# Attention with keys in two halves and seven-product weighted sums, for pairs of query tiles

## The diff under test

Query tiles are taken in pairs and keys in halves of 2048. Per batch there are two phases: each projects V for its half (16 tiles: 8 directly, 8 as block products) and runs all 16 pairs against it. The weighted sum of a pair is seven block products of 8 matmuls each, over sums of the weights (`p_sums`, 4 per pair on VectorE) and of V (`vt_sums`, 4 per phase); the results are put together by five additions on VectorE and two copies on ScalarE. Each half's weights are normalized before the product, by a second exponential of the same scores. The first half's output goes to HBM in float32 (`o1h`), is read back in the second, scaled on ScalarE and added on GpSimd. Half of x is stored to HBM in bfloat16 (`xbh`), as SBUF now holds less of it at a time. The special handling of the last three tiles goes.

```diff
# TensorE: weighted sum of a pair
             def attend(E_):
-                if E_ > 0:
-                    e.wait_ge(o_ev, E_ * 2)
-                for h in range(2):
-                    for q in range(4):
-                        if h == 0:
-                            e.wait_ge(pt_ld[q], 16 * (E_ + 1))
-                        for c in range(q * 8, q * 8 + 8):
-                            mm = e.matmul(ps[:, 4 + h, :], PT[:, c, :],
-                                          VP[:, c, h * TBW:(h + 1) * TBW],
-                                          start=(c == 0), stop=(c == NST - 1))
-                        mm.then_inc(pv_mm, 1)
...
+                e.wait_ge(pt_ld[0], 16 * (E_ + 1))
+                e.wait_ge(o_ac, 2 * E_)
+                product(4, P11, V11, True, False)
+                e.wait_ge(ps_dv, 4 * E_ + 2)
+                e.wait_ge(vt_dv, 4 * (ph + 1))
+                e.wait_ge(o_dv, 5 * E_)
+                product(5, R2, TV2, True, False)
+                last = E_ % NP == NP - 1
+                e.wait_ge(s_ev, 4 * (E_ + (1 if last else 2)))
+                product(2, R1, TV1, True, False)
+                e.wait_ge(pt_ld[1], 16 * (E_ + 1))
+                e.wait_ge(o_ac, 2 * E_ + 1)
+                product(4, P12, V21, False, True)
+                e.wait_ge(ps_dv, 4 * E_ + 3)
+                e.wait_ge(o_dv, 5 * E_ + 1)
+                product(5, R3, TV3, False, False)
+                e.wait_ge(ps_dv, 4 * E_ + 4)
+                e.wait_ge(o_dv, 5 * E_ + 2)
+                product(2, R4, V22, False, True)
+                e.wait_ge(o_dv, 5 * E_ + 3)
+                product(5, P22, TV4, False, True)
# TensorE: order in a phase (hf is the key half)
+                        scores(G, 0)
+                        if hf == 1 and G >= G0 + 3:
+                            ffn(G - 3, 0)
+                        scores(G, 1)
+                        if hf == 1 and G >= G0 + 3:
+                            ffn(G - 3, 1)
+                        if G > G0:
+                            attend(G - 1)
# VectorE: sums of the weights, additions of the products
+            def p_sums(E_):
+                for i in (3, 2, 0, 1):
+                    e.wait_ge(pt_ld[i], 16 * (E_ + 1))
+                e.tensor_tensor(out=R1, in0=P21, in1=P22, op=ADD).then_inc(ps_dv, 1)
+                e.wait_ge(ps_dv, 4 * E_ + 1)
+                e.tensor_tensor(out=R2, in0=R1, in1=P11, op=SUB).then_inc(ps_dv, 1)
+                e.tensor_tensor(out=R3, in0=P11, in1=P21, op=SUB).then_inc(ps_dv, 1)
+                e.wait_ge(ps_dv, 4 * E_ + 2)
+                e.tensor_tensor(out=R4, in0=P12, in1=R2, op=SUB).then_inc(ps_dv, 1)
+            def attend_out(E_, k):
+                if k == 0:
+                    e.wait_ge(pv_mm, 7 * E_ + 2)
+                    e.wait_ge(o_ac, 2 * E_ + 1)
+                    e.tensor_tensor(out=O12, in0=ps[:, 5, :], in1=O21,
+                                    op=ADD).then_inc(o_dv, 1)
...
# VectorE: order, first half
+                            if p >= 1:
+                                p_sums(G - 1)
+                            row_term(G, 0)
+                            scores_out(G, 0, 0)
+                            scores_out(G, 0, 1)
+                            neg_max(G, 0)
...
+                            row_term(G, 1)
+                            scores_out(G, 1, 0)
+                            scores_out(G, 1, 1)
+                            neg_max(G, 1)
+                            if p >= 1:
+                                for k in range(5):
+                                    attend_out(G - 1, k)
# VectorE: order, second half (its "if p >=" lines left out)
+                                p_sums(G - 1)
+                            scores_out(G, 0, 0)
+                                norm1(G - 2, 0)
+                            scores_out(G, 0, 1)
+                            neg_max(G, 0)
+                                a_scale(G - 2, 0)
+                                ffn_out(G - 3, 0)
+                            scores_out(G, 1, 0)
+                                norm1(G - 2, 1)
+                                quant(G - 2, 0)
+                            scores_out(G, 1, 1)
+                            neg_max(G, 1)
+                                a_scale(G - 2, 1)
+                                ffn_out(G - 3, 1)
+                                attend_out(G - 1, 0)
+                                quant(G - 2, 1)
+                                for k in range(1, 5):
+                                    attend_out(G - 1, k)
# ScalarE: two exponentials per tile and half
+            def softmax(G, t):
...
+                e.activation(out=Pb[:, t, :], in_=scor[:, t, :], func=AF.Exp,
+                             scale=INV32, bias=col(smx(t, 4)),
+                             accum_out=col(smx(t, 5))).then_inc(e1_ac, 1)
...
+                step(e.activation(out=col(smx(t, 7)), in_=col(smx(t, 5)), func=AF.Ln,
...
+                e.activation(out=Pb[:, t, :], in_=scor[:, t, :], func=AF.Exp,
+                             scale=INV32, bias=nb2).then_inc(p_ac, 1)
# ScalarE: order, second half (its "if p >=" lines left out)
+                                scale_o1(G - 1, 0)
+                                scale_o1(G - 1, 1)
+                                norm1(G - 2, 0)
+                            softmax(G, 0)
+                                scale_z(G - 2, 0)
+                                norm2(G - 3, 0)
+                                norm1(G - 2, 1)
+                            softmax(G, 1)
+                                attend_out(G - 1, 0)
+                                scale_z(G - 2, 1)
+                                norm2(G - 3, 1)
+                                attend_out(G - 1, 1)
# DMA transposes of the weights
+            def p_turn(G, i):
+                e.wait_ge(p_ac, 2 * G + i // 2 + 1)
+                if G > 0:
+                    e.wait_ge(pv_mm, 7 * (G - 1) + (1, 4, 5, 7)[i])
+                    e.wait_ge(ps_dv, 4 * (G - 1) + (3, 4, 3, 4)[i])
+                t, q = i // 2, i % 2
+                e.dma_start_transpose(out=PT[:, i], in_=Pb[:, t, q * 1024:(q + 1) * 1024]
+                                      ).then_inc(pt_ld[i], 16)
```

More of the change, by code:

```diff
@@ L28 @@
 NST = 32
-NPG = 32
+NP = 16
+KH = 2048
 NQP, NWG = 16, 6
+NPG = 48
+SEQ = ((4, 5, 6, 7, 0, 1, 2, 3), (0, 1, 2, 3, 4, 5, 6, 7))
 def build_nc():
@@ L129, in build_nc @@
         onesf = sb("onesf", [128, 128])
-        stats = sb("stats", [128, 128])
+        stats = sb("stats", [128, 272])
         with ExitStack() as c0:
[L132 to L137, removed]
-        with ExitStack() as c1:
[L139 to L142, removed]
@@ L152, in build_nc @@
[L152 to L155, removed]
+            w1s, w2s = sb("w1s", [128, 8, D], BF16, c0), sb("w2s", [128, 8, D], BF16, c0)
+        VP = sb("VP", [128, 16, D], BF16)
+        with ExitStack() as c1:
+            sb("vtm01", [128, 16, TBW], BF16, c1)
+            rt = sb("rt", [128, 4, TBW], F32, c1)
@@ new lines, in build_nc @@
+        with ExitStack() as cm:
+            scor = sb("scor", [128, 2, KH], F32, cm)
+            Pb = sb("Pb", [128, 2, KH], BF16, cm)
+            junk = sb("junk", [128, D], BF16, cm)
+            aqb = sb("aqb", [128, D], BF16, cm)
+            XR = [sb("xr%d" % i, [128, 2, D], F32, cm) for i in range(3)]
+            aqT = [sb("aqT%d" % i, [128, 8, 128], BF16, cm) for i in range(2)]
+            zq = sb("zq", [128, D], F32, cm)
+            PT = sb("PT", [128, 4, 8, 128], BF16, cm)
+            PS = sb("PS", [128, 4, 8, 128], BF16, cm)
+            O = sb("O", [128, 2, D], F32, cm)
+            xs = [sb("xs%d" % i, [128, D], F32, cm) for i in range(2)]
+            qtt = [sb("qtt%d" % i, [128, 8, 256], BF16, cm) for i in range(2)]
@@ new lines, in build_nc, with half_rows @@
+        ps = ctx.enter_context(nc.psum_tensor("ps", [128, 8, TBW], F32))
+        def half_rows(t, i):
+            return t[:, 4 * i:4 * i + 4, :].rearrange("p a (z t) -> p (a z) t", z=2)
+        XC = [x[:] for x in xc03] + [half_rows(x45, 0), half_rows(x45, 1),
+                     half_rows(x67, 0), half_rows(x67, 1)]
+        w3s, w4s = x45, vt
+        QTr = [half_rows(VP, r) for r in range(4)]
+        T1, T2, T3, T4 = (VTm[:, 0, 0:4, :], VTm[:, 0, 4:8, :],
+                          VTm[:, 1, 0:4, :], VTm[:, 1, 4:8, :])
@@ L162, in build_nc, with col, smx, tl @@
             "p a (z t) -> p (a z) t", z=2) for i in range(4)]
[L163 to L170, removed]
+        VT1, VT2, VT4, VT3 = [vt[:, 2 * i:2 * i + 2, :].rearrange(
+            "p a (z t) -> p (a z) t", z=2) for i in range(4)]
+        V11, V12 = VP[:, 0:8, 0:TBW], VP[:, 0:8, TBW:D]
+        V21, V22 = VP[:, 8:16, 0:TBW], VP[:, 8:16, TBW:D]
+        TV1, TV2, TV4, TV3 = VTm[:, 0], VTm[:, 1], VTm[:, 2], V12
+        P11, P12, P21, P22 = [PT[:, i] for i in range(4)]
+        R1, R2, R3, R4 = [PS[:, i] for i in range(4)]
```

(202 more changed lines are left out.)

1273 lines of the change are left out of this document (591 added, 682 removed).

## The program it belongs to

```python
Q, K, V = x @ W1 + b1, x @ W2 + b2, x @ W3 + b3
attn = softmax(einsum('bse,bte->bst', Q, K) / 32)
x = layernorm(x + einsum('bst,bte->bse', attn, V) @ W4 + b4)
w_scale = mean(abs(weight)) + 1e-8
a_scale = max(abs(x), axis=-1) + 1e-8
a_quant = round(clip(x / a_scale * 127, -128, 127))
y = einsum('bsi,oi->bso', a_quant, clip(round(weight / w_scale), -1, 1))
x = layernorm(x + y * (w_scale * a_scale / 127))
```

## Baseline

| what | before |
|---|---|
| median of 3 runs | 2512.22 us (2510.19 to 3018.06) |
| span of the profiled execution, slowest core | 2508.0 us (cores 2496.7 to 2508.0) |
| TensorE busy | 2467.7 us, 98% |
| VectorE busy | 1590.4 us, 63% |
| ScalarE busy | 500.0 us, 20% |
| GpSimd busy | 268.9 us, 11% |
| granted clock, both dies | 0.998 |
| chain that ended last | PE 96% (weighted sum 35%, scores 35%, quantized layer 8%) |
| HBM read, written | 113.78 MB, 54.53 MB |

### Profiler output for the unedited kernel

One profiled execution on the slowest core, in us unless ns is written; L12 is line 12 of the kernel. 1 busy time (PEld: TensorE's weight loads), 2 busy tenths in 40 slices (PEclk: granted clock), 3 DMA queues, 4 the chain that ended last, 5 costly groups with the idle time before them and its releaser, 6 DMA issues.

```text
span 2508.0 us, 34009 instructions; the slowest of 8 cores (2496.7 to 2508.0 us)
## 1 busy us (share of the span) xinstructions
PE 2467.7 (98%) x11449; PEld 1114.0 (44%) x11449; DVE 1590.4 (63%) x3130; ACT 500.0 (20%) x638; POOL 268.9 (11%) x226
## 2 busy tenths in 40 slices
PE   7999999999999999999999999999999999999998
PEld 3444444444444444444444444444444444444443
DVE  2647656666666666666657564666666666666666
ACT  1132111111111111111122212111111111111112
POOL 2000011111111111111100001111111111111110
PEclk9999999999999999999999999999999999999999
DMA  9962033333333333333586103333333333333332
GB/s 159 189 177 93 26 80 85 84 85 84 84 85 84 85 85 84 85 84 85 114 164 168 38 13 75 84 87 86 86 86 85 89 88 86 86 85 84 84 81 63
DMA packets 404153, 229.25 MB, mean 91 GB/s; under 512 B 342800, under 2 KB 377616, under 8 KB 403472
## 3 DMA queue, kind: packets, MB, share of 16 engines
q1 hardware_dynamic: 367376, 149.22, 26.2%
q0 software_dynamic: 36320, 75.51, 13.6%
q10 hardware_dynamic: 288, 2.36, 0.3%
HBM read 113.78 MB, written 54.53 MB: 67 GB/s over the span
## 4 chain that ended last, share of the span: by engine, by line
PE 96%; DVE 1%; DMA 1%; issue 0%; ACT 0%; POOL 0%; another core or an unknown queue 0%; DVEq 0%; ACTq 0%; SPq 0%; POOLq 0%
PE ps L423 35%; PE ps L397 35%; PE ps L410 8%; PE ps L334 6%; PE ps L246 6%; PE ps L319 2%; PE ps L229 1%; PE ps L472 1%; DMA w2s<-w2t 1%; PE ps L191 1%; DMA aqT<-aqb 0%; ACT Pb L1164 0%; PE ps L178 0%; DVE scor L768 0%
## 5 line engine op out<-in xcount | busy, mean ns | idle before, releaser
L397 PE MATMUL ps<-xT,qtt 128*128 128x512 bf16 x4096 | 904.1, 379 | 3.9 <-DVE VP L742 2.0
L423 PE MATMUL ps<-VP,PT 128*128 128x512 bf16 x4096 | 894.5, 379 | 1.1 <-DVE attn L890 1.1
L397 PEld LDWEIGHTS ps<-xT,qtt 128*128 128x128 bf16 x4096 | 399.9, 98 | 488.7 <-issue 5.7
L423 PEld LDWEIGHTS ps<-VP,PT 128*128 128x128 bf16 x4096 | 400.1, 98 | 485.3 <-issue 1.6
L768 DVE TENSOR_SCALAR_CACHE_REDUCE scor<-ps 128x1024 f32<-128x1024 f32 x256 | 312.6, 1222 | 278.6 <-PE ps L397 270.2
L1164 ACT ACTIVATE Pb<-scor,stats 128x4096 bf16<-128x4096 f32 x64 | 237.4, 3709 | 360.0 <-DVE stats L843 360.0
L410 PE MATMUL ps<-wqT,aqT 128*128 128x512 fp8e4 x992 | 227.1, 383 | 4.2 <-DMA aqT<-aqb 4.2
L890 DVE SCALAR_TENSOR_TENSOR attn<-ps,stats,r2b 128x512 f32<-128x512 f32 x128 | 96.1, 751 | 206.0 <-PE ps L423 190.0
L1146 ACT ACTIVATE stats<-stats,epsln 128x1 f32<-128x1 f32 x63 | 18.5, 294 | 1038.8 <-DVE stats L787 1038.8
L1286 POOL TENSOR_TENSOR r2b<-r2b,bob 128x1024 f32<-128x1024 f32 x64 | 149.9, 2343 | 431.5 <-DVE junk L777 431.5
L1307 POOL DMA_DIRECT2D r2b<-xt x64 | 36.9, 576 | 1444.8 <-DVE attn L890 1199.8
(11 more groups left out here) (165 smaller groups left out, 1623.6 us busy)
## 6 DMA issues: line engine op xcount, KB each, us to landing
r2b<-xt POOLq DMA_DIRECT2D x64, 512.0 KB, 4.1
out<-x SPq DMA_DIRECT2D x63, 512.0 KB, 3.0
xT<-xf POOLq DMA_DIRECT2D x16, 1024.0 KB, 25.8
qts<-VP SPq DMA_DIRECT2D x32, 512.0 KB, 5.2
qtt<-qts POOLq DMA_DIRECT2D x64, 256.0 KB, 4.4
wsa<-wt SPq DMA_DIRECT2D x8, 512.0 KB, 10.8
wst<-wt SPq DMA_DIRECT2D x8, 512.0 KB, 3.3
PT<-Pb SPq DMA_TRANSPOSE x256, 3.1
```

The costliest lines, as they stand in the source:

```text
L397: mm = e.matmul(ps[:, j % 4, :], qtt[:, i % 2, c, :], xT[:, c, j * TBW:(j + 1) * TBW], start=(c == 0), stop=(c == 7))
L423: mm = e.matmul(ps[:, 4 + h, :], PT[:, c, :], VP[:, c, h * TBW:(h + 1) * TBW], start=(c == 0), stop=(c == NST - 1))
```

## Expected

TensorE was taken to bound the kernel before. Pairs at 32 x (28 + 36.5) = 2,064 against 1,988 us add 76, V 7, tail and phase changes 15 to 20: 2,512 + 100 = 2,612 us; predicted 2,610, range 2,500 to 2,690.

## On the chip

Change in run time: +24.9%.

The changed kernel takes 3151.59 us (median of 5 runs, 3122.36 to 3264.21) against 2511.58 us (median of 5 runs). That is a ratio of 1.249 (95% interval 1.243 to 1.255): 624 us, a quarter, slower. The direction was forecast; the size was not (2,610 us).

The account below looks back on a forecast made before the run.

Parts of the forecast that it names:

- TensorE bounds the kernel before and gets 512 matmuls less: Weighted sums: TensorE works without gaps at 31.1 us per tile; 56 matmuls for 64 per pair and half save 110 us.
- First half: VectorE waits for the transposes and TensorE for VectorE, 28 us per pair: First-half pairs: VectorE's score eviction comes at about 9 us, where TensorE wants the bank at 6.9; 28 us per pair.
- The sums take 4 x 0.6 us: Head of each pair on VectorE: the four sums of the weights take 0.6 us each, before the score eviction.
- The last transpose lands 3.1 us after the last product: Between pairs: the fourth transpose starts only after the previous weighted sum's last product and lands 3.1 us later.
- ScalarE evicts the first product late, at 30 us instead of 26: Second half: ScalarE does both exponentials, 5.5 us with small steps, before evicting at about 30 us; TensorE wants it at 26.
- Second half 36 to 37 us per pair: Second-half pairs: late first eviction, then each product waits for a VectorE eviction of 0.69 us; about 36 to 37 us.
- Every matmul at 0.216 us: TensorE throughout: each matmul is priced at 0.216 us, as in the profile before.
- Tail and changes of phase 15 to 20 us, V 7: Outside the pairs: longer tail and phase changes add about 15 to 20 us, V's 32 more matmuls 7 us.

## Looking back

### Why the prediction was right in direction and far off in size

The main cause of the 624 us (3,135 against 2,510) is the block products' work on VectorE in the loop. Seven block products of 8 matmuls replace eight plain ones, and VectorE pays for it with four sums of 128x1024 weights per pair and three additions of products more. The four sums must wait for the last transpose, which may start only when the last product of the pair before is done; the next pair's score evictions stand behind them in VectorE's queue, and TensorE behind those. With plain products in their place, and so 110 us of matmuls more, the kernel took 2,729 us (one run) instead of 3,135: the block products cost 405 us net, some 515 of waits and slower clock against 110 saved. With nothing changed but the place of the four sums, behind the next pair's first two score evictions, it took 2,910, 225 less. The other 219 us against the kernel before stand with the split of the keys, the second exponential, the partial outputs and GpSimd's additions of them together. Of these, only the second exponential was tried alone (cut to 8 columns it gave 70 us in the changed kernel), so their shares stay open. With plain products most of that time lies in the second halves, 645 us in the first batch for 553 of matmuls.

The forecast for the changed kernel was 2,612 us. By core 1's trace, pairs of the second half, 46.7 us for 36.5, account for some 330 of the 474 us between it and core 1's 3,086.

- **That TensorE bounds the kernel before and gets 512 matmuls less:** right. TensorE was 98% busy; the changed kernel has 10,954 weight loads against 11,449, and 495 is what makes 512 fewer in the weighted sums, 15 fewer in the quantized layer and 32 more in V.
- **First half: VectorE waits for the transposes and TensorE for VectorE, 28 us per pair:** right, nearly. It measured 29.1 from pair to pair. With the sums moved behind the first tile's maximum and nothing else changed, the first half of the first batch fell from 489 to 431 us.
- **The sums take 4 x 0.6 us:** this is the step that failed first, a cost set too low. In the first half they take 2.8 us, in the second 8.6 on core 1 and 9.8 on the slowest, so 6 of the 10 us by which core 1's pairs of the second half exceed the forecast. There GpSimd runs six additions of 128x1024 per pair, three for each tile, and a VectorE addition with both inputs in SBUF waits until GpSimd's is over. With GpSimd's additions cut to 8 columns the sums came back to 2.8 us and the kernel to 2,951 us, 184 less. The profile before had a sign that VectorE can be held beside GpSimd: VectorE's L794, on 128x2 elements, had a mean of 984 ns where L800, on 128x1, took 214, and in the rows below it ends with a GpSimd addition, at 1027.3. It has one input tile, so more than sums of two tiles is held:

```profile
1024.95 2.34 POOL L1286 TENSOR_TENSOR r2b<-r2b,bob 128x1024 f32<-128x1024 f32 x1 [6.12 <-DVE junk L777]
...
1026.28 1.04 DVE L794 TENSOR_SCALAR stats<-stats 128x2 f32<-128x2 f32 x1
1027.69 0.21 DVE L800 TENSOR_SCALAR stats<-stats 128x1 f32<-128x1 f32 x1
```

  The Trainium skill has the hold of additions with two SBUF inputs as a rule ("SBUF — State Buffer", section "Who interferes with whom"): VectorE's second input comes through an interface that it shares with GpSimd, held by one of them for a whole instruction. The trace agrees: the sums end 0.5 to 0.6 us after GpSimd's addition, and the score eviction, with its one input in PSUM, keeps its 1,220 ns.
- **The last transpose lands 3.1 us after the last product:** too short in the second half, where it was 5.7 us on average on core 1 (3.5 in the first). With GpSimd's additions cut it didn't fall. The 1 MB load of the first half's outputs is issued at about that point (in one pair of core 6 at 1379.7 us, where the last product ended at 1380.3); that it delays the transpose wasn't tried, and the cause stays open.
- **ScalarE evicts the first product late, at 30 us instead of 26:** right as a wait (106 us in all, with the eviction at about 37 us on core 1), small as a cause. With the eviction put ahead of the second tile's exponentials, 35 us came back, and TensorE waited 103 us for VectorE's next addition instead.
- **Second half 36 to 37 us per pair:** 46.7 measured on core 1. Its parts by the forecast's own times: 5.7 us for 3.1 until the last transpose has landed, 8.6 for 2.4 for the sums, 23.1 for 24.5 from there to the first product's eviction (at 30), and 9.4 for 6.5 to the last product, where TensorE waits for VectorE's additions and part of the matmuls run at the lower clock.
- **Every matmul at 0.216 us:** wrong once TensorE waits. The granted clock was 0.905 on the median core, from 0.998. Of a second half, core 1's trace has

```profile
860.00:1500.00 640.00, 513.67 (x2079) 216.31 (x2078) 445.74 (x719) 316.87 (x536) 238.47 (x138) 0.88 0.43 109
```

  2,079 matmuls at 0.216 are 449 us, TensorE was busy for 514 and idle for 126, so the slower clock (0.88) added about half as much as the idle time. It went with the waits: over the whole kernel it was 0.937 with the sums moved, 0.952 with that, the earlier eviction and GpSimd's cut together, 0.972 with plain products, and 0.99 in the first half once the sums were moved. What it would cost by itself wasn't tried.
- **Tail and changes of phase 15 to 20 us, V 7:** too little. Outside the loops over query tiles (the tail counted with the loops) the kernel took 552 us where it took 502 (core 1 against core 4), 50 more; what in them costs it stays open.

### What to carry to other kernels

Before matmuls are traded for elementwise sums, follow one round of the loop in the order of each engine's queue, and ask what the sums wait for and what stands behind them; an instruction that needs the last result of the round before belongs behind the evictions that TensorE needs next (225 us here, by moving one call). VectorE's busy share (59%) said nothing of this. Price a VectorE instruction with two SBUF inputs by what GpSimd does at that time, and add to the waits of TensorE that the matmuls behind them may run at the lower clock (65 us beside 126 us of idle time in the stretch of core 1).

### What the runs showed of the hardware that I had not expected

The contention is by whole instructions, and only some of VectorE's take part: sums of two SBUF tiles went from 0.69 to up to 7.2 us, evictions from PSUM with one input stayed at 1.22. The one of 7.2 us waited for three GpSimd additions in a row, the second and third of which began after it did.

After an idle time of 14 us TensorE's matmuls start 0.43 us apart, with a granted clock of 0.50 (its 1.2 GHz level), and later 0.216 apart with a granted clock of 1.00 (2.4 GHz). The weight loads of the changed kernel on core 1, one for each matmul, show the change of pace:

```profile
841.78 0.14 PEld L467 LDWEIGHTS ps<-xc,qtt 128*128 128x128 bf16 x2 [14.45 <-issue]
842.20 0.15 PEld L467 LDWEIGHTS ps<-xc,qtt 128*128 128x128 bf16 x1 [0.28 <-issue]
...
845.61 0.15 PEld L467 LDWEIGHTS ps<-xc,qtt 128*128 128x128 bf16 x1 [0.28 <-issue]
845.91 4.42 PEld L467 LDWEIGHTS ps<-xc,qtt 128*128 128x128 bf16 x21 [0.15 <-issue]
```
